# Operand placement in the small stages of a three-layer block, order of key and constant loads, and a bank for transposed maxima

**Profile.** The page is one execution under the profiler, slowest core; times in us unless marked ns, Lnnn a source line. Parts: engine busy times, 40 slices in busy tenths (PEclk is TensorE's granted clock), DMA queues, the critical chain, the costliest instruction groups (busy, mean ns, idle before and its releaser), DMA issues.

```text
span 360.2 us, 7158 instructions; the slowest of 8 cores (356.9 to 360.2 us)
## 1 busy us (share of the span) xinstructions
PE 271.4 (75%) x2970; PEld 209.8 (58%) x2970; DVE 289.3 (80%) x328; ACT 161.1 (45%) x276; POOL 204.3 (57%) x159
## 2 busy tenths in 40 slices
PE   0736677879898889338639899899788872996993
PEld 0423445546565446217639768777588862786881
DVE  1556547687887475889999999999999999999932
ACT  1353156545777436015536372654263452142712
POOL 2001216674565100467779796775999997687500
PEclk9985669999999999856978999999999997799995
DMA  7734980000000000000000000000000000000000
GB/s 186 135 77 101 169 285 4 5 2 4 2 3 2 2 3 2 0 2 0 3 0 0 2 0 2 0 3 0 2 0 2 0 2 0 1 2 0 10 0 7
DMA packets 4496, 9.15 MB, mean 25 GB/s; under 512 B 1328, under 2 KB 2512, under 8 KB 4080
## 3 DMA queue, kind: packets, MB, share of 16 engines
q1 hardware_dynamic: 3888, 7.91, 10.0%
q10 hardware_dynamic: 576, 0.79, 0.8%
HBM read 6.57 MB, written 0.13 MB: 19 GB/s over the span
## 4 chain that ended last, share of the span: by engine, by line
DVE 38%; PE 9%; issue 8%; ACT 2%; POOL 1%; DVEq 0%
DVE b_ev_ring L1207 16%; DVE b_p_ring L1152 14%; PE ps L1346 6%; POOL b_p_ring L1252 1%; DVE s_g L491 1%; ACT b_p_ring L1298 1%; DVE s_o L386 1%; DVE s_g L472 1%; DVE s_xn L437 1%; DVE b_kmax L574 1%; PE ps L1362 1%; DVE b_kmin L575 1%; DVE b_low L595 1%; DVE b_m L594 0%; DVE s_g L460 0%
## 5 line engine op out<-in xcount | busy, mean ns | idle before, releaser
L1252 POOL TENSOR_TENSOR b_p_ring<-b_p_ring,b_m 128x2048 f32<-128x2048 f32 (+7 forms) x48 | 156.5, 3290 | 48.2 <-DVE b_p_ring L1152 47.8
L1298 ACT ACTIVATE b_p_ring<-b_p_ring 128x2048 f32<-128x2048 f32 (+7 forms) x48 | 66.4, 1409 | 45.1 <-POOL b_p_ring L1252 45.0
L1346 PE MATMUL ps<-k_first,b_ev_ring 128*128 128x128 f32 (+3 forms) x576 | 73.3, 278 | 14.0 <-DVE b_ev_ring L1207 14.0
L1152 DVE TENSOR_TENSOR b_p_ring<-ps,b_key 128x2048 f32<-128x2048 f32 (+7 forms) x48 | 79.3, 1655 | 4.1 <-PEq L603 4.1
L1207 DVE TENSOR_TENSOR b_ev_ring<-b_p_ring,ps 128x2048 f32<-128x2048 f32 (+7 forms) x48 | 78.8, 1651 | 0.6 <-ACT b_p_ring L1298 0.6
L957 DVE TENSOR_REDUCE a_negm<-ps 128x1 f32<-128x1024 f32 (+1 forms) x48 | 58.3, 1221 | 25.5 <-PE ps L772 25.2
L1346 PE MATMUL ps<-k_first,b_p_ring 128*128 128x128 f32 (+3 forms) x576 | 74.9, 283 | 1.9 <-ACT b_p_ring L1298 1.9
L1346 PEld LDWEIGHTS ps<-k_first,b_ev_ring 128*128 128x128 f32 (+3 forms) x576 | 63.7, 138 | 19.3 <-DVE b_ev_ring L1207 17.8
L1346 PEld LDWEIGHTS ps<-k_first,b_p_ring 128*128 128x128 f32 (+3 forms) x576 | 66.2, 141 | 4.3 <-ACT b_p_ring L1298 2.8
L942 ACT ACTIVATE a_ex<-ps 128x512 f32<-128x512 f32 (+1 forms) x96 | 45.1, 487 | 36.9 <-PE ps L803 25.7
L681 POOL CAST a_mrows<-a_negm 128x4 bf16<-128x4 f32 x48 | 9.1, 190 | 61.9 <-DVE a_negm L957 54.7
(11 more groups left out here) (147 smaller groups left out, 236.8 us busy)
## 6 DMA issues: line engine op xcount, KB each, us to landing
rk<-in_rk_rows SPq DMA_DIRECT2D x8, 256.0 KB, 9.5
k_wqkv<-in_wqkv SPq DMA_DIRECT2D x1, 2048.0 KB, 10.7
rk_all<-rows_k SPq DMA_DIRECT2D x12, 64.0 KB, 2.3
rk_all<-rows_k SPq DMA_DIRECT2D x6, 128.0 KB, 8.0
a_x_keys<-in_x_keys SPq DMA_DIRECT2D x2, 256.0 KB, 6.3
k_wo<-in_wo SPq DMA_DIRECT2D x1, 512.0 KB, 10.6
k_small<-in_small ACTq DMA_DIRECT2D x1, 419.5 KB, 7.6
k_halves<-in_halves SPq DMA_DIRECT2D x1, 352.0 KB, 10.6
```

The source lines that it names most:

```text
L1152: nc.vector.tensor_tensor(chunk(p_ring, c), over_rows(ps[:, Q_BANK], c), over_queries(key[:, buf, j0:j0 + ROWS, :], c), ALU.mult).then_inc ...
L1252: nc.gpsimd.tensor_tensor(pc, pc, over_rows(m[:, half].rearrange("p i h -> p (i h)"), c), ALU.subtract).then_inc(shifted.sem, 1)
L1298: nc.scalar.activation(pc, pc, ACT.Exp).then_inc(exp_done.sem, 1)
L1346: last = nc.tensor.matmul(ps[0:width, bank, b // IB * P:(b // IB + 1) * P], rows[:, r, b:hi].rearrange("p i h -> p (i h)"), k["ident"][:], ...
```

**Timings so far.**

| what | value |
|---|---|
| time, median of 3 runs (lowest, highest) | 361.42 us (361.0, 362.44) |
| the profiled execution's own time, and its span | 361.99 us, 360.2 us |
| busy share of the span: PE, DVE, ACT, POOL | 75%, 80%, 45%, 57% |
| granted TensorE clock, share of full speed, 20-30, 30-40, 40-50, 60-70 us | 0.73, 0.50, 0.67, 1.00 |
| granted clock in 152-180, 180-198, 198-235 us | 0.72, 0.81, 1.00 |
| busy in 152-336 us: DVE, POOL, PE | 181.3, 148.7, 146.4 us |

**Task.**

```python
x = x + attn_a(layernorm(x))   # causal differential attention, 32 score maps, head dim 4
x = x + ffn(layernorm(x))      # dense 128x128 plus one of four low-rank experts, top-1 routed
x = x + attn_b(layernorm(x))   # per token: 16 heads, outer product of 64 q by 64 k, causal, softmax
x = x + ffn(layernorm(x))

# attn_a: att = softmax(q k^T), pairs joined, then rms norm
att = att[:, :, 0] - lambda_full * att[:, :, 1]
out = (att @ v); out = out * rsqrt(mean(out * out) + EPS) * gamma
return out @ w_proj
# ffn: routing
proj = l2norm(x @ Wp.T + bp); logits = proj @ simn * scale
lw = softmax(logits); ret = where(arange(E) == argmax(lw), lw, 0)
# attn_b: all of q, k, v are vectors of 64 per head and token
scores = einsum('bshq,bshk->bshqk', Q, K) + causal mask
attn = einsum('bshqk,bshk->bshq', softmax(scores), V)
return attn @ Wo + bo
```

**Modification.** In the small stages, the DVE operations that read two operands from SBUF (or scale a SBUF operand by a column) are rewritten. The differential pair is joined by a reduction over heads that were scaled beforehand; squares, the norm's scaling (three of its six places) and the shift of the logits go to ACT; the logits used for ranking, the ranks and the rms factors lie in PSUM; the output bias is added by a matmul with a row of ones. Two batches of idle matmuls (9 and 4) are put on PE at the end of the first phase and before the first scores. The last four groups' keys and all constant rows are loaded in two halves of 512 columns, the first halves ahead of the rest. In the first eight runs the transposed maxima go to a bank of their own and no longer through the ring. The side work is put at later steps to match.

```diff
-            sp.dma_start(operand[t * GROUP_ROWS:(t + 1) * GROUP_ROWS, g0:g1, :],
-                         rows[g0 * GROUP_ROWS:g1 * GROUP_ROWS, part, :]).then_inc(spread[chunk], 16)
+            sp.dma_start(operand[t * GROUP_ROWS:(t + 1) * GROUP_ROWS, g0:g1, cols],
+                         rows[g0 * GROUP_ROWS:g1 * GROUP_ROWS, part, cols]).then_inc(spread, 16)
+
+
+def spread_of(p):
+
+    n, t = p % GROUPS, p // GROUPS
+    chunk = next(c for c, (g0, g1) in enumerate(CHUNKS) if g0 <= n < g1)
+    return len(CHUNKS) if chunk == len(CHUNKS) - 1 and t == 1 else chunk
...
-                sp.dma_start(rk[M_ROW:, n], a["rk_rows"]).then_inc(loaded_rows, 16)
+                sp.dma_start(rk[M_ROW:, n, :, 0:EARLY], a["rk_rows"][:, :, 0:EARLY]).then_inc(loaded_rows, 16)
...
+            pe.wait_ge(small_loaded, 16 * 3)
+            stay_awake(nc, k, ps_idle[:], 9)
...
         mine = slice(16 * part, 16 * part + 16)
         dve.wait_ge(self.heads_psum.sem, self.heads_psum.at(t, part + 1))
-        self.vector.mark(nc.vector.reciprocal(self.rd[:, mine], heads[:, :, A_V]))
+        self.vector.mark(nc.vector.reciprocal(heads[:, :, A_V], heads[:, :, A_V]))
+        self.vector.wait(dve)
+        self.vector.mark(nc.vector.tensor_tensor(self.rd[:, mine], heads[:, :, A_V], self.k["lam_row"][:], ALU.mult))
         self.vector.wait(dve)
         nc.vector.tensor_tensor(self.oh[:, mine, :], heads[:, :, 0:A_V], self.rd[:, mine].unsqueeze(2).broadcast_to([P, 16, A_V]),
                                 ALU.mult).then_inc(self.heads_read.sem, 1)
@@ -382,24 +403,25 @@
...
         dve.wait_ge(self.heads_read.sem, self.heads_read.at(t, 2))
-        pairs = self.oh[:].rearrange("p (n s) c -> p n s c", s=2)
-        self.vector.mark(nc.vector.scalar_tensor_tensor(self.o[:], pairs[:, :, 1, :], self.k["minus_lam"][:], pairs[:, :, 0, :], ALU.mult, ALU.add))
-        self.vector.wait(dve)
-        self.vector.mark(nc.vector.tensor_tensor(self.o_squares[:], self.o[:], self.o[:], ALU.mult))
-        self.vector.wait(dve)
-        self.vector.mark(nc.vector.tensor_reduce(self.ms[:, 0, :], self.o_squares[:], X, ALU.add))
-        self.vector.wait(dve)
-        nc.vector.tensor_scalar(self.ms[:, 1, :], self.ms[:, 0, :], 1.0 / A_V, EPS, ALU.mult, ALU.add).then_inc(self.ms_ready.sem, 1)
-
-    def scalar_rms(self, act, t):
+        nc.vector.tensor_reduce(self.o[:], self.oh[:].rearrange("p (n s) c -> p n c s", s=2), X, ALU.add).then_inc(self.o_joined.sem, 1)
+
+    def scalar_pair_squares(self, act, t):
+        act.wait_ge(self.o_joined.sem, self.o_joined.at(t, 1))
+        self.nc.scalar.activation(self.o_squares[:], self.o[:], ACT.Square).then_inc(self.o_squared.sem, 1)
+
+    def vector_mean_squares(self, dve, t):
+        dve.wait_ge(self.o_squared.sem, self.o_squared.at(t, 1))
+        self.nc.vector.tensor_reduce(self.ms[:, 0, :], self.o_squares[:], X, ALU.add).then_inc(self.ms_ready.sem, 1)
+
+    def scalar_rms(self, act, t, bank):
         act.wait_ge(self.ms_ready.sem, self.ms_ready.at(t, 1))
-        self.nc.scalar.activation(self.ms[:, 2, :], self.ms[:, 1, :], ACT.Ln).then_inc(self.rms_root.sem, 1)
+        self.nc.scalar.activation(self.ms[:, 1, :], self.ms[:, 0, :], ACT.Ln, scale=1.0 / A_V, bias=self.k["eps"][:]).then_inc(self.rms_root.sem, 1)
         act.wait_ge(self.rms_root.sem, self.rms_root.at(t, 1))
-        self.nc.scalar.activation(self.ms[:, 3, :], self.ms[:, 2, :], ACT.Exp, scale=-0.5).then_inc(self.rms_root.sem, 1)
-
-    def vector_scale(self, dve, t):
+        self.nc.scalar.activation(bank[:, P:P + D // A_V], self.ms[:, 1, :], ACT.Exp, scale=-0.5).then_inc(self.rms_root.sem, 1)
+
+    def vector_scale(self, dve, t, bank):
         dve.wait_ge(self.rms_root.sem, self.rms_root.at(t, 2))
-        self.nc.vector.tensor_tensor(self.o[:], self.o[:], self.ms[:, 3, :].unsqueeze(2).broadcast_to([P, D // A_V, A_V]),
+        self.nc.vector.tensor_tensor(self.o[:], self.o[:], bank[:, P:P + D // A_V].unsqueeze(2).broadcast_to([P, D // A_V, A_V]),
...
+    def scalar_norm(self, act, q, t):
+        nc, row = self.nc, self.root
+        nc.scalar.activation(row[:, 2:3], self.mv[:, 0:1], ACT.Copy, scale=-1.0).then_inc(self.mean_turned.sem, 1)
+        act.wait_ge(self.root_ready.sem, self.root_ready.at(q, 2))
+        act.wait_ge(self.mean_turned.sem, self.mean_turned.next(0))
+        nc.scalar.activation(row[:, 3:4], row[:, 2:3], ACT.Copy, scale=row[:, 1:2]).then_inc(self.mean_turned.sem, 1)
+        act.wait_ge(self.mean_turned.sem, self.mean_turned.next(0))
+        nc.scalar.activation(self.xn[:], self.x[:, t, :], ACT.Identity, scale=row[:, 1:2], bias=row[:, 3:4]).then_inc(self.xn_ready.sem, 1)
...
         nc.vector.tensor_tensor(self.pr[:], bank[:, DOWN:ROUTE], self.k["brow"][:, DOWN:ROUTE], ALU.add).then_inc(self.pr_ready.sem, 1)
+        self.vector.mark(nc.vector.tensor_tensor(self.logits(bank), bank[:, DOWN + PROJ:ROUTE], self.k["brow"][:, DOWN + PROJ:ROUTE], ALU.add))
         dve.wait_ge(self.pr_ready.sem, self.pr_ready.at(i, 1))
-        self.vector.mark(nc.vector.tensor_reduce(r[:, 0:1], self.pr[:, PROJ:], X, ALU.max))
-        self.vector.wait(dve)
-        nc.vector.tensor_scalar(self.g[:, 0], self.pr[:, PROJ:], r[:, 0:1], None, ALU.subtract).then_inc(self.shifted.sem, 1)
+        nc.vector.tensor_reduce(r[:, 0:1], self.pr[:, PROJ:], X, ALU.max).then_inc(self.highest.sem, 1)
...
     def scalar_squares(self, act, q):
-        i = ROUTE_OF_NORM[q]
+        nc, i, r = self.nc, ROUTE_OF_NORM[q], self.r
         act.wait_ge(self.pr_ready.sem, self.pr_ready.at(i, 1))
-        self.nc.scalar.activation(self.pr_squares[:], self.pr[:, 0:PROJ], ACT.Square, accum_out=self.r[:, 1:2]).then_inc(self.squared.sem, 1)
-
-    def vector_rank(self, dve, q):
+        nc.scalar.activation(self.pr_squares[:], self.pr[:, 0:PROJ], ACT.Square, accum_out=r[:, 1:2]).then_inc(self.squared.sem, 1)
+        act.wait_ge(self.highest.sem, self.highest.at(i, 1))
+        nc.scalar.activation(r[:, 8:9], r[:, 0:1], ACT.Copy, scale=-1.0).then_inc(self.shifted.sem, 1)
+        act.wait_ge(self.shifted.sem, self.shifted.at(i, 1))
+        nc.scalar.activation(self.g[:, 0], self.pr[:, PROJ:], ACT.Identity, bias=r[:, 8:9]).then_inc(self.shifted.sem, 1)
+
+    def vector_rank(self, dve, q, bank):
         nc, i, r = self.nc, ROUTE_OF_NORM[q], self.r
         dve.wait_ge(self.squared.sem, self.squared.at(i, 1))
         nc.vector.tensor_scalar(r[:, 2:3], r[:, 1:2], 1e-24, None, ALU.max).then_inc(self.clamped.sem, 1)
-        dve.wait_ge(self.shifted.sem, self.shifted.at(i, 1))
-        self.vector.mark(nc.vector.scalar_tensor_tensor(self.g[:, 1], self.g[:, 0], 0.0, self.k["rank4"][:], ALU.is_ge, ALU.mult))
+        dve.wait_ge(self.highest.sem, self.highest.at(i, 1))
         self.vector.wait(dve)
-        self.vector.mark(nc.vector.tensor_reduce(r[:, 5:6], self.g[:, 1], X, ALU.max))
+        self.vector.mark(nc.vector.scalar_tensor_tensor(self.ranks(bank), self.logits(bank), r[:, 0:1], self.k["rank4"][:], ALU.is_ge, ALU.mult))
+        self.vector.wait(dve)
+        self.vector.mark(nc.vector.tensor_reduce(r[:, 5:6], self.ranks(bank), X, ALU.max))
...
-        self.vector.mark(nc.vector.tensor_scalar(self.g[:, 2], self.g[:, 1], r[:, 5:6], r[:, 7:8], ALU.is_equal, ALU.mult))
+        self.vector.mark(nc.vector.tensor_scalar(self.g[:, 1], self.ranks(bank), r[:, 5:6], r[:, 7:8], ALU.is_equal, ALU.mult))
...
-                    spread_part(sp, rk_all, rows_k, TERM_K, part, chunk, keys_spread)
-                for part in range(3):
-                    spread_part(sp, rq, rows_q, TERM_Q, part, chunk, queries_spread)
-                if chunk == 1:
-                    for n in range(FIRST_ROWS_LOADED, GROUPS):
-                        sp.dma_start(rk[M_ROW:, n], a["rk_rows"]).then_inc(later_rows, 16)
+            for part in range(3):
+                spread_part(sp, rk_all, rows_k, TERM_K, part, 1, keys_spread[1])
+            for part in range(3):
+                spread_part(sp, rq, rows_q, TERM_Q, part, 1, queries_spread[1])
+            for part in range(3):
+                spread_part(sp, rk_all, rows_k, TERM_K, part, 2, keys_spread[2], slice(0, EARLY))
+            for part in range(3):
+                spread_part(sp, rq, rows_q, TERM_Q, part, 2, queries_spread[2])
+            for n in range(FIRST_ROWS_LOADED, GROUPS):
+                sp.dma_start(rk[M_ROW:, n, :, 0:EARLY], a["rk_rows"][:, :, 0:EARLY]).then_inc(later_rows, 16)
+            for part in range(3):
+                spread_part(sp, rk_all, rows_k, TERM_K, part, 2, keys_spread[3], slice(EARLY, T))
+            for n in range(GROUPS):
+                sp.dma_start(rk[M_ROW:, n, :, EARLY:], a["rk_rows"][:, :, EARLY:]).then_inc(last_rows, 16)
             for name in LARGE:
                 sp.dma_start(k[name][:], a[name]).then_inc(large_loaded.sem, 16)
...
             def maximum_rows(g):
+                pe.wait_ge(split_step.sem, split_step.at(g, 5))
+                if g < GROUPS:
```

(103 more changed lines are left out.)

136 lines of the change are left out of this document (76 added, 60 removed).

**Effect.** Change in run time: -2.9%.

| what | before | after |
|---|---|---|
| time, median of 4 runs each (lowest, highest) | 361.93 us (361.0, 364.69) | 351.75 us (351.68, 351.94) |
| ratio after to before, with its 95% interval | | 0.9707 (0.9653 to 0.9761) |
| the profiled execution's own time, and its span | 361.99 us, 360.2 us | 351.68 us, 349.6 us |
| start of the second attention on DVE, slowest core | 145.7 us | 153.0 us |
| second attention, first multiply to last residual addition, slowest core | 204.8 us | 187.2 us |

The kernel became some 10 us faster where 24 were forecast. The last three lines of the table say where: the second attention is 17.6 us shorter, but it starts 7.3 us later. With 0.3 us at the end this makes the 10.6 us by which the spans differ.

What follows compares the result with a forecast made beforehand. DVE was taken to bound the second attention, partly by waiting for POOL. From 361.4 us, 18 (held operations), 4 (wait for keys) and 2 (idle matmuls, clock, bank) were subtracted: 337 us, range 328 to 347.

Steps and rivals of the forecast that it cites:

- DVE bounds the second attention, and small operations of it are held by POOL: Second attention, 152 to 336 us: DVE busy 181 of 184 us; small SBUF operations take 25.4 us, 23 of it waiting.
- Why 18 and not 23: Second attention: of 23 us that DVE's small operations wait for POOL, 18 were counted as gain.
- The 5 us: Second attention: waiting not counted as gain (18 of 23 us), because POOL and PE are close behind and chunks couple engines.
- the coupling of the chunks: Second attention: chunks couple all four engines, one reason for counting only 18 of the 23 us.
- The first attention: First attention: reordered halves give back 4 of ACT's 5.69 us key wait; idle matmuls, clock and bank perhaps 2.
- The 4 us for the keys: First attention: ACT waits 5.69 us for the last groups' keys; reordered halves give 4 back, group 4's rows coming later.
- The clock: First attention, 30 to 50 us: clock was 0.50 to 0.67; a higher one with the separate bank gives perhaps 2 us.
- the 2 counted: First attention: perhaps 2 us gained from idle matmuls, a higher clock and the separate bank for maxima.
- The way to the other side: Both attentions: POOL and PE bound at once; rows and idle matmuls delay first scores 3 us; about 364 us; slower 0.02.

Runs made afterwards that it cites:

- run 0: Not a follow-up: first of the first attention's 16 runs inside the kernel; ACT's copy after it at 47.47 us before, 39.81 after the change (slowest core).
- run 8: Not a follow-up: one of the first attention's 16 runs, counted from 0; in the changed kernel PE waits 6.63 us before its first score matmul.
- run 7: Not a follow-up: one of the first attention's 16 runs, counted from 0; ACT's copy after it at 83.21 us before, 87.29 after (slowest core).

**Why the prediction was right about the direction and wrong about the size.**

337 us was forecast, 328 to 347, and 351.75 was measured. The sum had three terms: 18 us from DVE in the second attention, 4 from the wait of ACT for keys, 2 from idle matmuls, the clock and a separate bank for the transposed maxima. The first came out almost as forecast. The other two, 6 us forecast as a gain in the first attention, came out as a loss of 7.3, and there lies the error.

**DVE bounds the second attention, and small operations of it are held by POOL: right.** Ten operations that took 25.4 us on DVE take 1.4 there and 2.1 on ACT once they read one operand from SBUF or run on ACT. The stretch fell from 204.8 to 187.2 us, by 17.6 where 18 were counted. With only three norm scalings moved to ACT in the kernel before, the stretch fell by 6.6 us: the 11.2 us that they took on DVE, 10.2 of them waiting, less 3.7 for which a sum of two tiles is held instead, less 1.0 of added idle time.

**Why 18 and not 23: wrong reason.** The 5 us were put down to POOL and PE close behind DVE and to the coupling of the chunks. Most of the loss was a single instruction: the sum of two SBUF tiles, which the change left as it was, now falls 0.70 us behind the start of a POOL subtraction and takes 4.41 us in place of 0.69 (4.35 to 4.45 on all eight cores). Its four occurrences rose from 3.1 to 7.3 us. DVE's busy time in the stretch fell by 20.5 us: 24.0 by the ten operations and 0.7 by the other small ones, less these 4.2. Its idle time rose by 2.9, and 20.5 less 2.9 is the 17.6 measured. The coupling is at most those 2.9. So it is luck that the 5 us left out came so near: the reason given for them was mostly not the one that the trace shows.

**The first attention: this step failed.** Of the 5.4 us for which PE stood still while ACT waited for the last keys, it was said that the reordered halves give 4 back, "as the rows of group 4 now come later", and that the idle matmuls, the clock and the bank give perhaps 2. The wait did go, and the output of run 0 was ready 7.7 us earlier (16 runs, counted from 0). But the forecast followed the queue on which SyncE issues the loads only as far as the keys, left 1.4 us for the later constant rows, and put nothing for the loads behind them:

- The constant rows that come later are waited for themselves: PE stands still for 4.06 us before 46.24 us. At the end of run 4, 3.4 us of the lead were left.
- Halving the loads raised the issues shown ahead of the large weights from 16 to 30, and from 11.0 to 22.2 us. The weights began to load at 53.6 and no longer at 42.7 us. The change had moved POOL's scaling of those weights from its iteration 4 to iteration 6, ahead of the padding of the keys of run 8. POOL waited 3.77 us for them, scaled for 3.1, and PE stood still for 6.63. Runs 5 to 7 took 7.4 us longer on the slowest core. This is the main cause of the missing gain: with POOL's work on the weights alone moved behind the padding, and three iterations later, the kernel took 0.9507 of the time before (0.9421 to 0.9593) in place of 0.9707 (0.9653 to 0.9761), and the second attention started at 143.7 us in place of 150.5 in the median of the cores. By the two ratios that is some 7 of the 14 us that were missing; their intervals allow 2 to 12.
- The 4 us for the keys were too many as well. With the scaling out of the way the second attention started at 143.7 us; with the loads and the scaling put back as they were, and the rest of the change kept, at 146.2 (medians of the cores). So the halved loads bring 2.5 us there.
- Runs 8 to 15 took 65.1 us in place of 61.9. In the changed kernel with the loads and POOL's scaling put back as they were it was 65.1 too, so it comes with the rest of the change. With POOL's scaling moved as above and ACT's copies for the small stages put ahead of its padding it was 64.07 on seven of eight cores, which accounts for 1.1 us. Where the other 2.1 come from stays open: the new steps of the side work are the likeliest place (two other waits of PE for small stages add 1.5 us to what they were before, while its waits for DVE's and ACT's preparation of the second attention's first keys fell by 1.1), and were not tried one by one.

**The clock: half right.** In 30 to 40 us the granted clock was 0.82 in place of 0.50, as hoped. In 66 to 74 us, with PE busy for 1.4 of 8 us, it was 0.60, a mean near the lower of its two levels (1.2 GHz is 0.50), where the kernel before had 1.00 with 6.2 us busy. A higher clock gained little while the keys were still waited for: in the changed kernel with the loads and POOL's scaling put back, the clock in 30 to 40 us was 0.81 to 0.99 on its cores (0.50 to 0.74 before), and run 7 ended at 80.5 us, against 81.6 in the kernel before and 81.2 in the one with only the three norms moved (medians of the cores). So the idle matmuls and the separate bank, with all else that was kept, brought 0.7 to 1.1 us by there, of the 2 counted. What the idle matmuls bring alone was not measured.

**The way to the other side** was seen in part: rows that come late in the first attention. It was placed ahead of the first scores, which came earlier, and the loss fell behind them: on rows, on the weights' scaling, and on the small stages.

**What to carry to other kernels.**

When loads are split or reordered, follow the issuing queue to its last entry, and each engine that waits for that entry through its own program: work that nobody needs soon, placed ahead of work that somebody does, turns a late load into a stall elsewhere. When an operation is freed from a wait for another engine's long instructions, the next operation of the same kind in the program gets a new place against those instructions; count all such operations, not those that are held today. Add up a change by its stages, each with a sign of its own, before the stages are summed.

**What the runs showed of the hardware.**

- An issue on SP's queue did not get cheaper when a load was halved. Constant rows of 256 KB took 0.49 us each in the kernel before (four in 1.97 us), and 0.80 (four in 3.18) in the changed kernel with the loads put back. Halves of 128 KB took 0.92 (four in 3.66) and 0.75 (eight in 6.00). So 1 MB in whole rows held the queue for 1.97 to 3.18 us, and 1.5 MB in halves for 9.66.
- A held DVE operation can be held for longer than one POOL instruction. In the kernel before, the norm that took 6.62 us from 296.86 stretches over the boundary between two of POOL's subtractions. The timeline has the second as

```profile
298.91 4.50 POOL L1252 TENSOR_TENSOR b_p_ring<-b_p_ring,b_m 128x2048 f32<-128x2048 f32 x1
```

  and the norm ends with that one. Spans on POOL are rough, so the boundary may be off; but 6.62 us is longer than the longest of these subtractions, 4.61.
- A reduction over heads of a tile in SBUF (one input) and products with one operand in PSUM took 0.42, 0.28 and 0.22 us in the second attention of the kernel after. A sum with two operands in SBUF took up to 4.41, against 0.69 undisturbed.
